# Local attention layers: the two halves of a tile's squares are added on VectorE ahead of one matmul with ones

## The edit

The two halves of a tile's squares are added in place by VectorE, ahead of the tile's two products. One matmul with ones then sums the first half, which holds the sums, in place of two matmuls that accumulate. TensorE waits for the add in place of ScalarE's squares.

```diff
-        squared, added, tables_ready = sem("squared"), sem("added"), sem("tables_ready")
+        squared, halves_summed = sem("squared"), sem("halves_summed")
+        added, tables_ready = sem("added"), sem("tables_ready")
...
-                    pe.wait_ge(squared, tile_no(p, i) + 1)
+                    pe.wait_ge(halves_summed, tile_no(p, i) + 1)
                     wait_free(pe, side_free, n["side"])
-                    for f in range(2):
-                        mm = nc.tensor.matmul(side(n["side"])[:, 0:cols], headones[:], square[:, tile_no(p, i) % TILE_BUFFERS, f, 0:cols], start=f == 0, stop=f == 1)
-                    mm.then_inc(side_full, 1)
+                    nc.tensor.matmul(side(n["side"])[:, 0:cols], headones[:], square[:, tile_no(p, i) % TILE_BUFFERS, 0, 0:cols],
+                                     start=True, stop=True).then_inc(side_full, 1)
...
                     v.wait_ge(squared, t + 1)
+                    nc.vector.tensor_tensor(square[:, t % TILE_BUFFERS, 0, 0:cols], square[:, t % TILE_BUFFERS, 0, 0:cols],
+                                            square[:, t % TILE_BUFFERS, 1, 0:cols], ALU.add).then_inc(halves_summed, 1)
                     v.wait_ge(pair_full, use + 1)
```

## The computation

```python
def l2norm(t):
    return t / jnp.maximum(jnp.linalg.norm(t, axis=-1, keepdims=True), 1e-12)
...
def attn_layer(x, Wqkv, qs, ksc, Wo):
    qkv = x @ Wqkv
    q, k, v = jnp.split(qkv, 3, -1)
    ...
    q = l2norm(q) * qs
    k = l2norm(k) * ksc
    ...
    q = q * cos * scale + rotate_half(q) * sin * scale
    k = k * cos * inv + rotate_half(k) * sin * inv
    out = local_attention(q, k, v)
    ...
    return out @ Wo
for i in range(DEPTH):
    x = attn_layer(shift_tokens(x), Wqkv[i], q_scale[i], k_scale[i], Wo[i]) + x
    x = ffn_layer(shift_tokens(x), ln_g[i], ln_b[i], W1[i], b1[i], W2[i], b2[i]) + x
```

## The kernel as it stood

| what | before |
|---|---|
| median time of 3 runs | 1146.06 us |
| profiled execution: its time | 1146.8 us |
| its span, the slowest core (spans of all: 1131.9 to 1145.0) | 1145.0 us |
| granted TensorE clock of that core (of all cores: 0.928 to 0.941) | 0.928 |
| TensorE matmul busy | 1009.0 us (88%) |
| VectorE busy | 775.6 us (68%) |
| ScalarE busy | 524.8 us (46%) |
| GpSimd busy | 473.7 us (41%) |
| sums of squares, line 1336, 384 instructions on TensorE | 84.7 us |

### Its profile

The page is one execution under the profiler, slowest core; times in us unless marked ns, Lnnn a source line. Parts: engine busy times, 40 slices in busy tenths (PEclk is TensorE's granted clock), DMA queues, the critical chain, the costliest instruction groups (busy, mean ns, idle before and its releaser), DMA issues. The chain is left out here.

```text
span 1145.0 us, 18997 instructions; the slowest of 8 cores (1131.9 to 1145.0 us)
## 1 busy us (share of the span) xinstructions
PE 1009.0 (88%) x6830; PEld 688.2 (60%) x6830; DVE 775.6 (68%) x1132; ACT 524.8 (46%) x984; POOL 473.7 (41%) x406
## 2 busy tenths in 40 slices
PE   6769889988998899988899999898998998997996
PEld 3345445544554465556666767676776776775875
DVE  2766785677577757545773778587886876874663
ACT  3423434443444344443542655365574564553542
POOL 2213763377337735554431344243542532531310
PEclk9989999999999999998995989799998998986898
DMA  7165125313531344224000004001201300400000
GB/s 204 29 145 113 28 65 124 69 28 71 109 70 33 79 97 103 41 66 92 1 2 1 1 1 94 1 1 28 66 2 21 74 1 5 89 2 1 1 2 5
DMA packets 79308, 56.26 MB, mean 49 GB/s; under 512 B 56976, under 2 KB 66286, under 8 KB 76782
## 3 DMA queue, kind: packets, MB, share of 16 engines
q1 hardware_dynamic: 78832, 54.52, 21.7%
q10 hardware_dynamic: 384, 0.52, 0.2%
HBM read 23.44 MB, written 0.13 MB: 21 GB/s over the span
## 5 line engine op out<-in xcount | busy, mean ns | idle before, releaser
L460 ACT ACTIVATE pt<-ps 128x460 f32<-128x460 f32 (+3 forms) x256 | 129.7, 521 | 209.7 <-PE ps L610 133.5
L381 POOL TENSOR_TENSOR keysum<-pt,keysum 128x460 f32<-128x460 f32 (+3 forms) x148 | 166.4, 1125 | 117.5 <-ACT pt L460 108.0
L754 DVE TENSOR_REDUCE mpart<-ps 128x1 f32<-128x1024 f32 (+3 forms) x128 | 140.1, 1116 | 75.5 <-PE ps L582 68.5
L1208 POOL TENSOR_TENSOR probs<-probs,rden_l 96x1024 f32<-96x1024 f32 (+4 forms) x50 | 88.6, 1772 | 243.1 <-DVE rden_l L1536 243.0
L1199 POOL TENSOR_TENSOR rot<-parts 128x384 f32<-128x384 f32 (+6 forms) x96 | 102.9, 1076 | 138.1 <-DVE parts L1505 137.6
L609 PE MATMUL ps<-qx,kx 128*128 128x460 f32 (+3 forms) x256 | 114.2, 446 | 18.7 <-ACT qm L478 10.7
L1372 PE MATMUL ps<-qk 32*96 32x128 f32 (+4 forms) x1600 | 117.5, 291 | 0.0
L628 PE MATMUL ps<-pt,vv 128*64 128x460 f32 (+3 forms) x512 | 112.5, 552 | 0.0
L1372 PEld LDWEIGHTS ps<-qk 32*96 32x96 f32 (+4 forms) x1600 | 94.3, 166 | 19.2 <-issue 10.2
L582 PE MATMUL ps<-kx,qx 128*128 128x512 f32 (+3 forms) x256 | 87.2, 422 | 12.8 <-DVE mpart L754 4.4
L1251 ACT ACTIVATE vb<-ps 128x512 f32<-128x512 f32 (+4 forms) x50 | 29.9, 598 | 146.6 <-PE ps L1345 146.4
(11 more groups left out here) (160 smaller groups left out, 1827.7 us busy)
## 6 DMA issues: line engine op xcount, KB each, us to landing
kx<-shared_a SPq DMA_DIRECT2D x24, 256.0 KB, 3.1
kx<-shared_b SPq DMA_DIRECT2D x24, 256.0 KB, 3.4
km<-shared_a SPq DMA_DIRECT2D x24, 256.0 KB, 4.0
shared_a<-in_Wqkv SPq DMA_DIRECT2D x24, 256.0 KB, 6.1
qx<-shared_c SPq DMA_DIRECT2D x64, 64.0 KB, 2.8
wv_l<-in_Wqkv SPq DMA_DIRECT2D x6, 512.0 KB, 5.5
wo_l<-in_Wo SPq DMA_DIRECT2D x6, 512.0 KB, 5.6
qm<-shared_c SPq DMA_DIRECT2D x32, 64.0 KB, 3.0
```

The costliest lines, as they stand in the source:

```text
L381: nc.gpsimd.tensor_tensor(out, new, old, ALU.mult if first else ALU.add).then_inc(summed[False], 1)
L460: nc.scalar.activation(pt[:, (KB * n + kb) % PT_BUFFERS, q], score_bank(x)[:, q], ACT.Exp, scale=DH ** -0.5).then_inc(pt_ready, 1)
L754: nc.vector.tensor_reduce(mpart[:, h % 2, i, k:k + 1], slot(n)[:, 0:k1 - k0], AX.X, ALU.max)\
L1208: nc.gpsimd.tensor_tensor(buf, buf, rden[0:queries, j % 2, :].unsqueeze(2) .to_broadcast([queries, HEADS_AT_ONCE, keys]), ALU.mult).then_i ...
```

## A guess before measuring

The prediction took TensorE to set the pace most of the time, with VectorE a close second. Its terms, 36 - 18 - 6, gave a gain of 12 us and a forecast of 1134 us, range 1112 to 1160 us.

## Timing with the edit

Slower: a run takes 7.4% more time than it did.

The change made the kernel slower: 1235.32 us, the median of 10 runs, against 1146.99 us. The ratio is 1.0744, with a 95% interval of 1.0701 to 1.0788, some 85 us of 1147. (The medians are of all runs; the ratio leaves out those in which one half of the chip was disturbed, and so gives a little less.)

The account below looks back on a forecast made before the run.

Parts of the forecast that it names:

- The work taken from TensorE, "some 36 us": TensorE's sums: half of each tile's sums removed, 0.33 to 0.43 us a tile, some 36 us off the path.
- The clock, "6 us": A TensorE with less to do and more waits is at 1.2 GHz more often; 6 us lost.
- The new waits, "18 us": Ahead of each tile's sum TensorE waits until VectorE's queue reaches the tile, and banks come free later; 18 us lost.
- The add, "0.55 us, 53 us": One VectorE add per tile, 0.55 us, 53 us over 96 tiles, stopping part of the gain in VectorE's busiest stretch.
- The other side, "106 us of adds, 1160 us": Adds take 106 us, VectorE becomes the limit, holding up sums and projections; about 1160 us; chance of slower 0.30.

## Afterwards

### Why the prediction was wrong

The main cause of the 85 us is that TensorE now waits for every tile's sum until VectorE's queue comes to it, and has less work between its gaps; its clock falls with that. These two parts alone, the wait and the missing matmul with no add at all, took 1196.3 us, 4.2% of the 7.4%. VectorE's add brings the rest: about 1.9% for its work (with an operand from PSUM the whole change took 1217.6 us, and 1217.6 against 1196.3 is 1.8 to 1.9%), and 1.2% for standing still behind GpSimd (1217.6 to 1235.3 us by their ratios). Across all of it, the time at 1.2 GHz rose from 150 to 273 us a core. A us there does the work of half a us at 2.4 GHz, so it accounts for at most 62 of the 79 us by which the cores' mean span grew; the rest, 18 us, is the growth of span x clock. In the kernel with the wait and the missing matmul alone, span x clock was 1061 us, 3 less than before, while the mean span was 52 us longer and 262 us of it were at 1.2 GHz. How much the clock costs exactly stays open: no kernel held it fixed, and matmuls that nobody waits for cost nothing at half speed.

**The work taken from TensorE, "some 36 us".** This is the step that failed: the prediction counted half of each tile's sums, 36 us, as time off the path. With one matmul fewer per tile, and nothing else changed, span x clock was only 15 us shorter, and the kernel was 1.2% slower (1163.1 us), with 197 us at 1.2 GHz in place of 150; and giving the changed kernel all of this work back, as a dummy matmul ahead of the wait, lost no time (1229.7 us). The prediction took a TensorE busy 93% as proof that its work is the path. But it works in a ring with ScalarE, VectorE and GpSimd, and a part of what it no longer did became gaps: with the matmul alone taken away it waited 11.6 us for ScalarE's squares ahead of the sums, from 2.5 us.

**The clock, "6 us".** The direction was right: a TensorE with less to do and more waits was at 1.2 GHz more often, in 26.8 stretches a core after 520 us in place of 14.4. The term was too small by up to ten times (at most 62 us). The trace of before had the warning: 10 us at a clock of 0.55 right after 10 us in which TensorE was busy 7.47. The change made such stretches commoner. The Trainium skill, page "TensorE: Matmul & The Clock Gate", section "HAM oscillation — how this bites in real kernels", describes a matmul kernel that falls to the slow clock again and again because TensorE pauses for a DMA between groups of matmuls. The trace agrees that the falls repeat, but here TensorE waits for other engines, 2.7 us at the longest in the changed kernel's local layers. That taking work away brings more falls is what the runs of this case show (+1.2% for the removal alone).

**The new waits, "18 us".** TensorE's time without a matmul grew by 47 us, and its idle time ahead of the sums from 3.5 to 52.2 us. The wait for VectorE's place alone, with no work added, cost 2.8% (1179.8 us), some 32 us. ScalarE had squared a tile at 992.9 us and VectorE reached the add at 994.6, after factors, a residual sum and a sum of probabilities of other work. The prediction named this wait and priced it far too low, from the small waits of another line.

**The add, "0.55 us, 53 us".** It took 0.69 us, 66.2 us in all, a small miss. The prediction let it stop only part of the gain: VectorE's busiest stretch was to go from 81 to about 88 us of 100. But that stretch, 800 to 900 us, holds the sums of 20 tiles, and 20 adds of 0.55 us give 92 us, more than is left to TensorE there after 20 x 0.38 us come off its 93. The add stands ahead of the products that release the next projections, and while nobody waited for it, it cost 5.5% (1211.4 us), and 0.6% (1153.8 us) with an operand from PSUM, where it does not stand still for GpSimd. The row from which it was priced mixes widths from 66 to 480 columns; its 228 ns is of 66 columns.

**The other side, "106 us of adds, 1160 us".** This was the prediction's way to a slower kernel, with VectorE as the limit. The direction was right, and its reason, GpSimd on the same memory, is a true one; but the adds took 66 us and the kernel 1235, because the sum left TensorE's clock and its wait out of this branch.

The parts do not add up one by one: the add alone, the wait alone and the missing matmul alone are 5.5, 2.8 and 1.2%, which is more than 7.4. Standing still behind GpSimd is worth 4.9% where nobody waits for the add (1.0551 against 1.0060) and 1.2% inside the change. I think that the waits overlap, each hiding a part of the other; no run shows which ones.

### What to carry to other kernels

Before taking work from TensorE, look for stretches with a clock of 0.5: if gaps bring them on, less work can be slower, and the busy share in them proves nothing. A sum moved to another engine makes its consumer wait for that engine's place in its queue, so price the queue ahead of it and not the instruction alone. An instruction of VectorE with two operands in SBUF has two prices: one beside an idle GpSimd and one beside a working one. Price it by how often it will meet each, or give it an operand in PSUM. In the changed kernel, over all eight cores, 323 of 768 adds began during a two-operand instruction of GpSimd and took 1.15 us in the mean; the 210 that met an idle GpSimd took 0.35 us.

### What the runs showed of the hardware

An add of VectorE with both operands in SBUF that starts during a two-operand instruction of GpSimd waits for its end, whatever its own length: 8 columns took 0.16 us in the mean beside an idle GpSimd, and 0.92 us beside a working one, the middle half ending 23 to 28 ns after it. With one operand in PSUM there was no such effect (0.36 us beside a working GpSimd, 0.35 us beside an idle one). The Trainium skill, page "SBUF — State Buffer", section "SBUF: two separate sides", says that a GpSimd instruction that reads SBUF and a VectorE instruction with two SBUF inputs share a pair of ports as an exclusive lock, and that the one that starts first holds it for its whole length. The trace agrees where GpSimd is first.

Taking 96 fp32 matmuls (192 instructions) out of this kernel made it 1.2% slower with nothing else changed (1163.1 us), 1.4% slower where TensorE already waited for VectorE's place (1196.3 us against 1179.8), and 2.0% where VectorE also had an add to do (1217.6 us against 1194.9). Each time there were more stretches at 1.2 GHz: 16.9 a core from 14.4, 23.5 from 16.0, and 25.6 from 15.8.
